# Cross-attention and routed experts on one core: no priming of semaphores, another set and order of first loads, two one-hot rows for sixteen, four banks for the first maxima, and matmuls into unused banks

**Trace summary.** The page is one execution under the profiler, slowest core; times in us unless marked ns, Lnnn a source line. Parts: engine busy times, 40 slices in busy tenths (PEclk is TensorE's granted clock), DMA queues, the critical chain, the costliest instruction groups (busy, mean ns, idle before and its releaser), DMA issues.

```text
span 783.5 us, 12173 instructions
## 1 busy us (share of the span) xinstructions
PE 696.0 (89%) x4160; PEld 574.2 (73%) x4160; DVE 450.5 (57%) x1133; ACT 348.7 (45%) x668; POOL 375.7 (48%) x365
## 2 busy tenths in 40 slices
PE   4768799999999987519999999999999999999993
PEld 3334455565555644419999999999999999999993
DVE  3673588878888667633645645446446454364431
ACT  2125163534535336014545554455455554555551
POOL 1530123413133135152665775766757668666643
PEclk8769899999999998758999999999999999999997
DMA  5679747765884754023251431512504425122222
GB/s 191 164 152 233 201 84 185 198 152 137 181 233 94 166 176 131 27 60 136 33 153 25 107 87 25 163 19 33 149 20 113 86 29 163 35 33 46 41 31 25
DMA packets 57330, 84.58 MB, mean 108 GB/s; under 512 B 20825, under 2 KB 45331, under 8 KB 54973
## 3 DMA queue, kind: packets, MB, share of 16 engines
q1 hardware_dynamic: 42053, 65.67, 30.6%
q0 software_dynamic: 14784, 17.47, 13.2%
q10 hardware_dynamic: 432, 0.66, 0.2%
HBM read 41.82 MB, written 20.68 MB: 80 GB/s over the span
## 4 chain that ended last, share of the span: by engine, by line
PE 35%; POOL 12%; issue 8%; DVE 3%; ACT 1%; DMA 0%; POOLq 0%; DVEq 0%; ACTq 0%
PE bank L1108 18%; PE bank L1092 15%; POOL out L1258 5%; POOL xin L1233 4%; POOL b2g L1249 2%; DVE ys L1194 2%; PE bank L1076 1%; DVE hl L1204 0%; PE bank L626 0%; DMA xin<-rows,near 0%; POOL xr L972 0%; POOL xin L1267 0%; ACT hh L1149 0%; PE bank L619 0%; POOL near L1225 0%
## 5 line engine op out<-in xcount | busy, mean ns | idle before, releaser
L1204 DVE TENSOR_TENSOR hl<-hf,hh 128x360 fp32r<-128x360 f32 x192 | 114.3, 602 | 194.7 <-ACT hf L1149 194.7
L1258 POOL DMA_INDIRECT out<-ys,near x72 | 132.6, 1841 | 130.2 <-DVE ys L1194 115.6
L1149 ACT ACTIVATE hh<-bank,b1s 128x360 fp32r<-128x360 f32 x192 | 107.8, 562 | 195.1 <-issue 99.4
L1108 PE MATMUL bank<-w2h,hh 128*120 128x256 f32 x576 | 162.3, 282 | 3.9 <-DVE ys L1194 3.5
L1108 PE MATMUL bank<-w2l,hh 128*120 128x256 f32 x576 | 161.8, 281 | 0.0
L1108 PE MATMUL bank<-w2h,hl 128*120 128x256 f32 x576 | 161.8, 281 | 0.0
L1108 PEld LDWEIGHTS bank<-w2h,hh 128*120 128x120 f32 x576 | 104.5, 181 | 6.5 <-issue 5.4
L1233 POOL DMA_INDIRECT xin<-rows,near x72 | 94.3, 1310 | 30.6 <-issue 23.6
L693 ACT ACTIVATE pr<-bank 102x512 f32<-102x512 f32 (+1 forms) x96 | 55.8, 592 | 114.7 <-PE bank L529 114.3
L1149 ACT ACTIVATE hf<-bank,b1s 128x360 f32<-128x360 f32 x192 | 106.2, 553 | 0.0
L1108 PEld LDWEIGHTS bank<-w2l,hh 128*120 128x120 f32 x576 | 104.6, 182 | 0.0
(11 more groups left out here) (126 smaller groups left out, 986.0 us busy)
## 6 DMA issues: line engine op xcount, KB each, us to landing
qs<-qh SPq DMA_DIRECT2D x96, 128.0 KB, 2.4
w1raw<-w SPq DMA_DIRECT2D x8, 1024.0 KB, 4.8
w2raw<-w SPq DMA_DIRECT2D x8, 1024.0 KB, 8.3
qs<-ql SPq DMA_DIRECT2D x48, 128.0 KB, 2.5
rows<-row SPq DMA_DIRECT2D x8, 528.0 KB, 3.3
xt<-x SPq DMA_DIRECT2D x8, 512.0 KB, 5.4
xr<-x SPq DMA_DIRECT2D x8, 512.0 KB, 5.0
out<-x SPq DMA_DIRECT2D x8, 512.0 KB, 3.3
```

The lines of the kernel that those rows point to most:

```text
L1108: mm = pe.matmul(YB[t][0:TT, 0:D], h_[:, m % NH, TT * t:TT * t + TT], w_[eo][:, m, :], start=first, stop=final)
L1149: act.activation(h_[:, m % NH, 0:n], HB[at % 3][:, 0:n], ACT.Gelu_apprx_tanh, bias=b1s[:, e, m:m + 1]).then_inc(s[ready], 1)
L1204: dve.tensor_tensor(hl[:, m % NH, 0:n], hf[:, m % NH, 0:n], hh[:, m % NH, 0:n], ALU.subtract)\
L1258: pool.indirect_dma_start(out[:, :], bass.IndirectOffsetOnAxis(ap=near[eo][:, 3 * c + t:3 * c + t + 1].bitcast(U32), axis=0), ys[0:TT, y0, ...
```

**Starting point.**

- median of three runs: 786.81 us (785.59 to 788.0)
- the profiled execution, its own time: 785.33 us
- its span: 783.5 us
- busy: PE / DVE / ACT / POOL: 89% / 57% / 45% / 48%
- mean granted TensorE clock: 0.945
- DMA: 84.58 MB, mean 108 GB/s

**Computes.**

```python
x = x + attention(layernorm(x), ctx_1024, ctx_1024)   # (4, 1024, 256) queries, (4, 77, 256) context, 16 heads of 16
x = x + experts(layernorm(x))                         # 8 experts, 256 -> 1024 -> 256

# attention: q, k, v = a @ W + b, by heads
scores = jnp.einsum('bhld,bhsd->bhls', q, k) * SCALE
weights = jax.nn.softmax(scores, axis=-1)
out = jnp.einsum('bhls,bhsd->bhld', weights, v) ...  @ Wo + bo

# experts: each token goes to its top 2 of 8, in order, as far as the capacity of 1076 reaches
probs = softmax(xf @ Wg); topv, topi = top_k(probs, 2); gates = topv / sum(topv)
h = gelu(einsum('ecd,edh->ech', expert_in, W1) + b1)
y = einsum('ech,ehd->ecd', h, W2) + b2
out = sum over the two of gate * y[dest]
```

**Change tried.**

- No semaphore is primed, and the first block with its barrier is gone; its loads and clears are the first instructions of each engine in the one block that is left. Loads of the first x chunk follow the context at once; the second x chunk is loaded when the first is normalized; the biases have a semaphore of their own; of the one-hot constants only two rows are loaded; `wo`, `wgs` and `bo` come later.
- The one-hot rows are 2 for each tile in place of 16; VectorE writes the negated maxima in four parts (24 columns for 16), and two small DMAs place them.
- The keys of batch 0 for the maxima are read where they were made (`kbh`), and those of batch 1 are copied from there; only batches 2 and 3 go through DRAM.
- For the first chunk, ScalarE issues half of the DMAs that stack the queries.
- The first chunk's maxima use four PSUM banks, not two.
- TensorE multiplies into unused banks: 11 times ahead of the context's keys, 3 times ahead of the transposes of the second chunk, 5, 4 and 1 times within step 8, 5 times ahead of the last slot table and 8 times after it.

```diff
-KROWS = 3 * 2 * HD + H
+KROWS = 3 * 2 * HD + 2
...
-            c[96 + GH * g + hl, C_OH + TW * t + p0:C_OH + TW * t + p0 + n] = 1
+            c[96 + hl - j, C_OH + TW * t + p0:C_OH + TW * t + p0 + n] = 1
...
-def prime(eng, semaphores):
-
-    for one in semaphores:
-        eng.sem_inc(one, 1)
-
-
-def after(count, primed=1):
-
-
-    return (max(count, 0) if isinstance(count, int) else count) + primed
+def after(count, primed=0):
+
+    return max(count, 0) + primed
...
-        nm = brief("nm", [P, SUB, H], F32)
-        nmt = brief("nmt", [H, CH], F32R)
+        nm = brief("nm", [P, SUB, 2 * NT], F32)
+        nmt = brief("nmt", [2 * NT, CH], F32R)
...
-    with ExitStack() as start:
-        block = start.enter_context(nc.Block())
-        counts = [*s.values(), *q_stacked, *whole["e"].values(), whole["s_w"], *row_stored]
...
-            prime(act, counts[4::5])
...
-            prime(pe, counts[0::5] + counts[1::5])
...
-            prime(dve, counts[2::5] + counts[3::5])
...
+    MAXB = (banks[2:4], [banks[2], banks[3], banks[0], banks[1]])
...
+        def sync_first(sp):
+            sp.dma_start(cx, ctxT).then_inc(cs["ctx"], 16)
+            sp.dma_start(xt[:], xv[0]).then_inc(s["x_loaded"], 16)
+
+        def act_first(act):
+            act.dma_start(wkv, watt[:, 0:2]).then_inc(cs["wk"], 16)
+            act.dma_start(bc[:], bcols).then_inc(cs["bias"], 16)
+            act.dma_start(cc[:, 0:P], cst[:, 0:P]).then_inc(cs["ident"], 16)
+            act.dma_start(bv_row[:], brows[0:1, :].to_broadcast([P, D])).then_inc(cs["bias"], 16)
...
         def sync_context(sp):
             sp.dma_start(wq[:], watt[:, 2]).then_inc(cs["wq"], 16)
-            sp.dma_start(cc[:, P:C_N], cst[:, P:C_N]).then_inc(cs["cst"], 16)
-            for dst, src in ((wo[:], watt[:, 3]), (wgs[:], wg), (bo_row[:], brows[1:2, :].to_broadcast([P, D]))):
-                sp.dma_start(dst, src).then_inc(cs["rest"], 16)
+            for lo, hi in ((P, C_OH), (C_IO, C_N)):
+                sp.dma_start(cc[:, lo:hi], cst[:, lo:hi]).then_inc(cs["cst"], 16)
+            sp.dma_start(cc[96:98, C_OH:C_IO], cst[96:98, C_OH:C_IO]).then_inc(cs["cst"], 16)
+            sp.wait_ge(s["xn_ready"], after(SUB))
+            sp.dma_start(xt[:], xv[1]).then_inc(s["x_loaded"], 16)
             sp.wait_ge(cs["kbh"], 2)
-            sp.dma_start(kbm[:].bitcast(F32), kbh[:, 0].bitcast(F32)).then_inc(s["kbm_loaded"], 16)
             for r in (0, 64):
                 first_keys(sp, r, kbh, cs["k_first"])
...
-            if a_on and b_on and u == 1:
-                sp.wait_ge(cs["diag"], 16 * (B - 1))
+            if a_on and b_on and u == 1 and n > 0:
...
-                for m in range(2):
-                    for t in range(3):
-                        p0, at = 64 * m + HD * t, 2 * (3 * m + t)
-                        for r, src in ((0, qh), (32, qh), (64, ql)):
-                            sp.dma_start(qs[r:r + 32, v, at:at + 2, :].bitcast(F32),
-                                         src[p0:p0 + 32].bitcast(F32)).then_inc(q_stacked[v], 16)
+                for m in range(2 if b_on else 1):
+                    stack_queries(sp, m, v)
...
-                sp.dma_start(qs[96:112, v, :, :].bitcast(F32),
-                             bcast(nmt[:].bitcast(F32).rearrange("h (a c) -> h a c", a=1), [H, NT, CH]))\
-                  .then_inc(q_stacked[v], 16)
+                for r in range(2):
+                    sp.dma_start(qs[96 + r:97 + r, v, :, :].bitcast(F32),
+                                 nmt[NT * r:NT * r + NT, :].bitcast(F32)).then_inc(q_stacked[v], 16)
...
+                    for dst, src in ((wo[:], watt[:, 3]), (wgs[:], wg), (bo_row[:], brows[1:2, :].to_broadcast([P, D]))):
+                        sp.dma_start(dst, src).then_inc(cs["rest"], 16)
                     sp.wait_ge(cs["kbh"], 2 * B)
-                    sp.dma_start(k_diag[1].rearrange("p (m c) -> p m c", m=2), kbh[:, 1].bitcast(F32))\
-                      .then_inc(cs["diag"], 16)
+                    sp.dma_start(kbm[:].bitcast(F32), kbh[:, 1].bitcast(F32)).then_inc(s["kbm_loaded"], 16)
                     keep_keys(sp, 0, kbh, cs["kept"])
...
+        def stack_queries(eng, m, v):
+
+            for t in range(3):
+                p0, at = 64 * m + HD * t, 2 * (3 * m + t)
+                for r, src in ((0, qh), (32, qh), (64, ql)):
+                    eng.dma_start(qs[r:r + 32, v, at:at + 2, :].bitcast(F32),
+                                  src[p0:p0 + 32].bitcast(F32)).then_inc(q_stacked[v], 16)
...
+        def pe_busy(pe, times):
+
+            for _ in range(times):
+                pe.matmul(SC[1][:], ident, cc[:, 0:512], start=True, stop=True)
+
+        def pe_busy_first(pe):
+
+            pe.wait_ge(cs["tables_clear"], 2)
+            zeros = lo_hot[:].rearrange("p c t -> p (c t)")
+            for _ in range(11):
+                pe.matmul(banks[7][:], zeros[:, 0:P], zeros[:, 0:512], start=True, stop=True)
...
+            if k == NCH:
+                pe.wait_ge(s["p_ready"], after(NT * k))
...
                 if f_on and t == T_SPREAD:
-
+                    if not b_on:
+                        pe_busy(pe, 5)
...
                 if f_on and t == T_X2T:
+                    if not b_on:
+                        pe_busy(pe, 4)
...
                 if f_on and t == T_POS:
-
+                    if not b_on:
+                        pe_busy(pe, 1)
...
+            if ln_on and a_on and not b_on:
+                pe_busy(pe, 3)
...
+            pe_busy_first(pe)
             pe_context(pe)
             steps(pe, pe_step)
+            pe_busy(pe, 5)
             pe_table(pe, NCH)
+            pe_busy(pe, 8)
             ffn["tensor"](pe)
...
+                    if not b_on:
+
+                        act.wait_ge(s["q_hi"], after(2 * (a + 1)))
+                        act.wait_ge(s["q_lo"], after(2 * (a + 1)))
+                        stack_queries(act, 1, v)
...
-                dve.tensor_scalar(nm[:], mx[:], -1.0, None, ALU.mult).then_inc(s["negmax"], 1)
+                for r in range(2):
+                    for side in range(2):
+                        dve.tensor_scalar(nm[:, :, NT * r + side:NT * r + NT:2].rearrange("p i (g j) -> p i g j", j=3),
+                                          mx[:, :, 8 * side:8 * side + 8].rearrange("p i (g h) -> p i g h", h=GH)
+                                          [:, :, :, r:r + 3], -1.0, None, ALU.mult).then_inc(s["negmax"], 1)
```

More of the change, by code:

```diff
@@ L249, in attention_and_experts @@
             kbl = psb("kbl", [P, B, 2, 8 * S], F32R)
-    c_names = """tables ctx wk ident cst wq rest small k v kf kh kl vf fill kbh kbl hot ones_set
+    c_names = """tables ctx wk bias ident cst wq rest small k v kf kh kl vf fill kbh kbl hot ones_set
         k_first k_first_low v_first diag kept kept_low tables_clear base_set""".split()
     cs = {n: sem("c_" + n) for n in c_names}
-    with ExitStack() as start:
-        block = start.enter_context(nc.Block())
-        counts = [*s.values(), *q_stacked, *whole["e"].values(), whole["s_w"], *row_stored]
[L259 to L268, removed]
-            prime(act, counts[4::5])
[L272 to L276, removed]
-            prime(pe, counts[0::5] + counts[1::5])
-        @block.vector
-        def _(dve):
-            prime(dve, counts[2::5] + counts[3::5])
[L282 to L290, removed]
     late = lambda name, shape, dt: ctx.enter_context(nc.sbuf_tensor(name, shape, dt, side="right"))
@@ L298, in attention_and_experts @@
     x2t = late("x2t", [P, KC, CH], F32)
-    QS = 16 * 19
+    QS = 16 * 20
     xv = x.rearrange("(c i p) d -> c p i d", i=SUB, p=P)
@@ L350, in values, with dve_first, pool_first @@
                               src[:, :, HD * hl:HD * hl + HD]).then_inc(loaded, 16)
+        def sync_first(sp):
[6 more added lines that the diff above has]
+            act.dma_start(bv_row[:], brows[0:1, :].to_broadcast([P, D])).then_inc(cs["bias"], 16)
+            act.wait_ge(cs["fill"], 1)
+            act.activation(ex[:], half[:], ACT.Exp).then_inc(cs["tables"], 1)
+        def dve_first(dve):
+            dve.memset(hi_hot[:], 0.0).then_inc(cs["tables_clear"], 1)
+            dve.memset(table[:], 0.0).then_inc(cs["base_set"], 1)
+            for a in range(2):
+                dve.memset(base[:, a:a + 1], float(CH // 2 * (a - 2))).then_inc(cs["base_set"], 1)
+        def pool_first(pool):
+            pool.memset(half[:], -0.5).then_inc(cs["fill"], 1)
+            pool.memset(lo_hot[:], 0.0).then_inc(cs["tables_clear"], 1)
         def keys_kept(eng):
-            eng.wait_ge(cs["diag"], 16 * (B - 1))
+            eng.wait_ge(cs["diag"], 16 * (B - 2))
             eng.wait_ge(cs["kept"], 16 * 24)
@@ L369, in pe_context @@
             pe.wait_ge(cs["ctx"], 16)
-            pe.wait_ge(cs["wk"], 48)
+            pe.wait_ge(cs["wk"], 16)
             for m in range(2):
@@ L384, in act_context @@
         def act_context(act):
-            act.wait_ge(cs["cst"], 16)
```

(41 more changed lines are left out.)

**Predicted.** The start was taken to be bound by SyncE's chain of issues, with TensorE almost always busy between the attention's ends. 9 us kept from the start plus 5 us in step 8 gave 14 us: 773 us, range 764 to 781.

**After the run.** Change in run time: -1.6%.

The changed kernel takes 774.74 us, median of four runs (773.41 to 779.04), against 786.9 for the kernel before, now of four runs; the ratio is 0.984, with a 95% interval of 0.981 to 0.987. The medians are 12.2 us apart.

What follows compares the result with a forecast made beforehand.

Steps and rivals of the forecast that it cites:

- the prediction's first step: At the start, the scores are bound by the chain of SyncE's issues, not arithmetic; first scores started at 47.96 us.
- x earlier: At the start, asking for x about 6 us earlier brings the first queries and keys forward by about 4 us.
- Half of the stacking issued by ScalarE: At the start, sending half of the first stacking from ScalarE removes some 5 us of issues.
- The landing of the first chunk's maxima: Ahead of the first scores, two rows of maxima should land in about 3 us where 6.03 was taken.
- not 12: At the first scores, the start's gains were to sum to 12 us.
- 3 us taken back before the steady steps: After the first scores, loads moved behind them and SyncE's long queue of stores take back about 3 us.
- the 9 that were forecast: Of the 12 us at the first scores, 9 us stay after about 3 are taken back before the steady steps.
- Step 8: Added matmuls hold the clock at 1.0, not 0.50 between stages; 5 of 6 us counted, as VectorE ends some waits.
- the stages that were to be halved: In step 8, output projection (3.89) and logits (3.58) lose about half, 3.7 us; transposes, slot table, experts' first matmuls about 2.3.
- The other side: Added matmuls do not raise the clock and end late, crowded first loads cancel the start's gain: 791 us; slower 0.03.

**Why the prediction was right about the time, and which of its steps were off.**

**The main cause.** The kernel is faster because SyncE issues its DMAs back to back from the first stacked keys to the last stored keys, at 21.8 to 81.5 us before and 18.7 to 71.4 us after, and the first reciprocal of the output projection waits until the stored keys have landed. It came at 82.86 us and comes at 72.77, and in all eight executions it starts 1.37 to 1.39 us after the last of these stores is issued. Of these 10.1 us 8.05 are left where step 8 begins, of 9.9 us in the whole span. Three runs show what shortens the queue up to the first maxima. Given back to SyncE, the nine stackings that ScalarE issues cost 5.7 us at the first reciprocal, 4.5 at step 8 and 3.4 in the span (median 779.42 us). With the barrier put back, moving x's load behind it cost 3.8 us at both points and 2.5 in the span (median 780.4 against 777.19 us). Two banks for the first maxima, in place of four, took 2.4 us more for them; SyncE stood idle for 2.7 us (the queries came 1.2 us late in that execution, too), and the kernel took 778.88 us. These prices do not add up to the gain: they were taken one at a time, and they overlap.

One part of the queue no run takes apart. The last fourteen stores ahead of the reciprocal were issued in 8.0 us where the kernel before needed 11.8, and in 8.0 to 8.1 in all seven executions of the changed code, so none of the three causes above explains these 3.8 of the 10.1 us. The stores follow the request for the second chunk's maxima, which are two rows now and reached the scores after 3.6 us where sixteen took 6.2. The smaller transfer may be the reason, but that is not shown: no run puts the sixteen rows back.

That the start is bound by the chain of SyncE's issues and not by arithmetic was the prediction's first step, and it holds: without any of the added matmuls the first scores start at 38.42 us (39.23 with them), though TensorE takes 1.18 us for the first two and not 0.70. The Trainium skill, DMA: Bandwidth & Descriptors, section Issuing engines are not separate DMA queues, says that initiating DMAs on several engines at once only saves the sequencer's time to initiate them, usually small relative to the transfer. The traces agree that the transfers themselves were no quicker for it: from the request for the maxima to the scores it took 3.6 us with SyncE alone and 5.6 with ScalarE issuing too. They also show that issue time can be what a stage is made of: 18 issues of 0.6 us stood in a row in the kernel before.

**x earlier: 4 us forecast at the first keys, 3.0 measured.** The early request shares the DMA engines with the context and the weights, as was said, but it lost more by that than was allowed for: x was asked for 6.0 us earlier and its statistics began 2.4 us earlier, at 8.50 us. The first keys came 3.0 us earlier, as one transfer that SyncE issued ahead of them (0.57 us) is gone.

**Half of the stacking issued by ScalarE: 5 us forecast, 4.7 measured** where the maxima are asked for, by the run that gives it back. This term held.

**The landing of the first chunk's maxima: a gain of 3 us forecast, 0.5 measured.** This step failed together with the one before it: from the request to the scores it took 6.03 us with sixteen rows and 5.57 with two. With SyncE alone issuing, the two rows did take 3.6 us, and for the second chunk it went from 6.2 to 3.6. So the two gains were added up, but with the second issuer most of what the smaller transfer saves is lost (4.2 to 5.6 us in the six executions that have it): the DMA engines are busy throughout 25 to 35 us (shares of 0.92 and 1.04), and the maxima are asked for at 33.66. The first scores therefore came 8.7 us earlier and not 12.

**3 us taken back before the steady steps by loads moved behind the first scores and by the long queue of stores: not so, and 2 us lost later.** From the first maxima to the last stores the queue did take back 2.0 us (29.7 us for 27.7), but the last stores, issued in 8.0 us and not in 11.8, gave more than that again, and at the first reciprocal 10.1 us stood. Then the steady steps, for which nothing was forecast, lost 2.0 us, and 0.8 to 3.0 in the seven executions of the changed code. Of the seven steps the first and the last took no longer than before, and the five between them 0.2 to 0.8 us longer. VectorE writes the negated maxima in four parts, 0.42 us where one part took 0.19, which would be 0.2 us a step; that is argued from the two numbers, and no run isolates it. The granted clock dips three times in this stretch (0.63 at 100 to 104 us, 0.59 at 232 to 236, 0.63 at 276 to 280) where it dipped twice before, and the step with the second dip lost the 0.8. So 8.05 us at step 8 met the 9 that were forecast by luck: two terms were too large, the quicker stores and the slower steps were missing, and the errors cancel.

**Step 8: 5 us forecast for the added matmuls, 1.85 gained from there to the end, and 0.8 of that theirs by the traces with and without them.** This is the term that was mis-sized most. The clock did rise, but of the stages that were to be halved one got longer: the output projection took 5.26 us for 3.89, and the logits 2.77 for 3.58. The forecast took the projection's 3.89 us to be at the low clock; it had run at the high one already, with a granted clock of 1.00 from 316 to 320 us, behind the slow spread of the reciprocals (3.57 us). The spread, now 1.99 us, gained nothing, since the projection waits for VectorE, and VectorE's split of the weights (4.23 us) ends later. The eight matmuls ahead of the experts gained little more: in five of the six executions that have them the experts' first matmuls begin at the high clock, fall to the low one after about a microsecond, and come back some 3 us later; in the sixth they begin at the low one and stay there for 5.8 us. Without them they begin at the low clock and are back after 3 us too, and in the kernel before after 4.9. At half the speed these 1.8 us more are the 0.9 us gained behind step 8, which is not the added matmuls' doing, as the kernel without them has it too. From step 8's reciprocal to the experts' first matmul it takes 44.76 us, against 45.54 without any of the added matmuls and 45.81 before. In the two executions with a projection of 3.89 us it takes 43.4 and 43.5, so the added matmuls are worth 0.7 to 2.2 us there, by where the clock falls.

That where the clock falls differs from run to run is shown by the same code of step 8: the projection took 5.2 us in three executions and 3.89 in two. The Trainium skill, TensorE: Matmul & The Clock Gate, Part 1, says that the same kernel shows another number of matmuls at the low clock from run to run, by the phase of the clock gate when it starts. The five traces agree that it differs; that the phase is the reason, they do not show.

**The other side.** The forecast's way to a slower kernel was that the added matmuls end after the data they bridge to. This did not happen: the last slot table's matmuls, behind five of them, started 0.26 us after GpSimd had finished its table (332.99 to 333.25 us), as in the kernel before (340.84 to 341.10 us).

**What stays open.** The whole time without the added matmuls is 777.78 us, 2.9 us above a kernel that lacks only the five ahead of the spread, run beside it, while the traces place only 0.8 us of it in step 8. Of the other 1.6 us in its span 1.1 stand at the first reciprocal, where the changed kernel and the one without the five, the same up to there, differ by 0.4; they lie in the issue of twelve stores, 7.89 us for 6.44, which took up to 7.6 in kernels that have the added matmuls. So whether the added matmuls of the start are worth anything, no run tells. The cost of priming and barrier by themselves, nothing by the span (773.6 us with them and without them), is open by the median of the times (777.19 us). The sixteen rows of maxima, the moved loads and the new path of the second batch's keys were not put back one by one.

**What to carry to other kernels.**

Where transfers are issued by one engine in program order, read that engine's issues in the timeline first: if they stand back to back, the stage is as long as their count times the length of one, and what starts the first of them earlier, takes issues away or gives them to a second engine shortens it nearly one for one. Do not add to this what a smaller transfer saves by itself: with a second issuer the landing of the maxima gained 0.5 us here, where it gained 2.4 with one. Read the gain where the queue ends, not at the first consumer. Before adding matmuls to keep the clock up, look at what ends the wait behind each stage and at which stages run at the high clock already: here they paid nothing where VectorE ended the wait, and nothing in a projection that was at the high clock.

**What the runs showed of the hardware that was not expected.**

Issues were slower while two engines issued into full DMA engines: SyncE's stackings took about 0.6 us each in the kernel before, and up to 0.8 (1.65 us for two) with ScalarE issuing beside it and shortly after, ScalarE's 0.63 to 0.94. Which of the two slows them is open. A load asked for at the same time with fewer others under way landed earlier: x's statistics began at 7.88 us with SyncE's later loads held behind a barrier and at 8.50 to 8.82 without. And the granted clock fell in the experts' first layer, with matmuls back to back (0.80 us for two where the two ahead took 0.59); ahead of it TensorE had been idle from 340.8 to 344.7 us but for 0.8 us of transposes.
